# A two-layer decoder: loads of the joined attention stage issued in the experts' program, its first and last batch normalized by VectorE, its layer norm statistics in the loop taken by ScalarE

**Profiler page.** How to read it: one execution, slowest core, us unless ns; L and a number is a source line. 1 busy time by engine, 2 the same in 40 slices (tenths; PEclk the granted TensorE clock), 3 DMA queues, 4 the chain that set the end, 5 groups by cost and what they waited for, 6 DMA issues and landing times. The chain is left out here.

```text
span 2137.0 us, 38176 instructions
## 1 busy us (share of the span) xinstructions
PE 1586.4 (74%) x9306; PEld 1037.7 (49%) x9307; DVE 1345.7 (63%) x4455; ACT 851.6 (40%) x1808; POOL 832.6 (39%) x1073
## 2 busy tenths in 40 slices
PE   5978999769999957856565656565654364999994
PEld 4865555536766733433333333333332253676673
DVE  2544444344444423899999999999999815444443
ACT  1214444112222213657574757575755421222222
POOL 1331111025555533243535353535353313555554
PEclk9999999779999977887787778877766576999998
DMA  7500000321221233000000000000030052122123
GB/s 255 164 5 11 11 10 6 129 69 32 32 34 32 33 95 118 6 1 7 1 6 0 6 0 6 0 6 0 6 119 1 1 202 75 32 34 32 32 34 94
DMA packets 68007, 92.88 MB, mean 43 GB/s; under 512 B 8306, under 2 KB 60404, under 8 KB 67380
## 3 DMA queue, kind: packets, MB, share of 16 engines
q1 hardware_dynamic: 45460, 66.19, 9.1%
q0 software_dynamic: 17472, 20.50, 6.1%
q10 hardware_dynamic: 4960, 4.99, 0.8%
HBM read 70.65 MB, written 21.01 MB: 43 GB/s over the span
## 5 line engine op out<-in xcount | busy, mean ns | idle before, releaser
L1455 PE MATMUL c_t<-ident,c_prob 128*128 128x128 f32 x512 | 112.2, 358 | 315.2 <-POOL c_prob L1250 312.7
L1250 POOL TENSOR_TENSOR c_prob<-w_up,c_prob 128x512 f32<-128x512 f32 x128 | 162.6, 1270 | 440.9 <-ACT c_prob L1811 440.9
L1942 DVE MATCH_REPLACE8 w_up<-c_top,w_up 128x256 f32<-128x256 f32 x768 | 308.7, 409 | 0.3 <-issue 0.2
L2471 PE MATMUL e_u<-w_up,e_xgT 128*128 x624 | 285.5, 601 | 1.9 <-DVE e_xgT L2553 1.4
L1938 DVE MAX8 c_top<-w_up 128x8 f32<-128x256 f32 x768 | 286.3, 414 | 0.6 <-DVE c_top L1938 0.3
L2492 PE MATMUL e_yb<-w_down,e_hidT 128*128 x1248 | 282.5, 379 | 1.1 <-DVE e_hidT L2561 1.1
L2492 PEld LDWEIGHTS e_yb<-w_down,e_hidT 128*128 128x128 f32 x1248 | 231.2, 190 | 30.7 <-issue 2.5
L1455 PEld LDWEIGHTS c_t<-ident,c_prob 128*128 128x128 f32 x512 | 72.3, 177 | 357.9 <-POOL c_prob L1250 302.2
L2521 ACT ACTIVATE e_hid<-e_raw 128x512 f32<-128x512 f32 x156 | 98.3, 630 | 275.2 <-DVE e_raw L2573 275.2
L2573 DVE TENSOR_TENSOR e_raw<-e_u,r_bias_up 128x512 f32<-128x512 f32 x156 | 107.9, 691 | 154.3 <-PE e_u L2471 154.3
L1811 ACT ACTIVATE c_prob<-w_up,c_neg_max 128x256 f32<-128x256 f32 x256 | 115.9, 500 | 214.7 <-DVE w_up L1942 214.7
(11 more groups left out here) (322 smaller groups left out, 3022.9 us busy)
## 6 DMA issues: line engine op xcount, KB each, us to landing
w_up<-in_L_up SPq DMA_DIRECT2D x16, 1024.0 KB, 13.9
w_down<-in_L_down SPq DMA_DIRECT2D x16, 1024.0 KB, 12.0
r_bias_up<-in_L_b_up SPq DMA_DIRECT2D x2, 4096.0 KB, 18.7
c_cT<-in_ctxT SPq DMA_DIRECT2D x16, 256.0 KB, 2.7
x_rows<-x_all SPq DMA_DIRECT2D x2, 2048.0 KB, 8.7
sums<-x_all SPq DMA_DIRECT2D x2, 2048.0 KB, 7.7
x_all<-in_x ACTq DMA_DIRECT2D x1, 2048.0 KB, 13.2
e_bias_down<-in_L_b_down SPq DMA_DIRECT2D x2, 1024.0 KB, 4.7
```

The source lines that it names most:

```text
L1250: nc.gpsimd.tensor_tensor(prob[:, u % 2, :, :], kept[:, u % 2, :, :], prob[:, u % 2, :, :], ALU.subtract).then_inc(c_p_ready, 1)
L1455: last = nc.tensor.transpose(t_bank[:, c:c + P], prob[:, u % 2, h, kt * P:(kt + 1) * P], g.ident[:, :])
L1942: last = nc.vector.match_replace(rest[:, u % 2, h, :], top8[:, u % 2, h, r, :], src[h], NEG)
L2471: last = nc.tensor.matmul(up_bank[c][:, :], xgT[:, k, :], g.w_up[:, bass.ds(at, 512)], start=k == 0, stop=k == KC - 1)
```

**Starting point.**

- median of 3 runs: 2138.59 us (2138.45 to 2142.65)
- the profiled execution, its own time: 2138.82 us
- its span: 2137.0 us
- busy: PE / DVE / ACT / POOL: 1586.4 / 1345.7 / 851.6 / 832.6 us
- layer 0 experts' tiles: about 445 to 776 us
- joined stage: 778.6 to 1728.1 us, its batch loop 866.5 to 1701.5
- layer 1 router and placing: 1730.2 to 1788 us
- layer 1 experts' tiles and output: 1789 to 2137 us

**Computes.**

```python
x = _layernorm(x + _L0_attn_ref(x, ...))            # state-space mixer by FFT
x = _layernorm(x + _L0_xattn_ref(x, ctx, ctx, ...)) # 16 heads, causal
x = _layernorm(x + _L0_ffn_ref(x, ...))             # 8 experts, top 2
x = _layernorm(x + _L1_attn_ref(x, ...))            # 16 heads, self attention
x = _layernorm(x + _L1_xattn_ref(x, ctx, ctx, ...)) # 16 heads of 16, top 32 of 256 keys
x = _layernorm(x + _L1_ffn_ref(x, ...))             # router MLP, 8 experts, top 2

def _layernorm(x, axis=-1, eps=1e-05):
    m = jnp.mean(x, axis=axis, keepdims=True)
    v = jnp.var(x, axis=axis, keepdims=True)
    return (x - m) / jnp.sqrt(v + eps)
```

**Change tried.**

1. `load_rows(0)`, `load_rows(1)` and the three loads of `ws` are issued by SyncE inside layer 0's `expert_phase`: `ws` (it lies in the experts' up weights) when the last up-projection is done, the rows when the last scatter has landed. In the joined stage SyncE loads cT, the other six batches of rows, and `wc`; ScalarE issues nothing. GpSimd leaves the phase without waiting for the last landing.
2. In both expert phases the last tile's weight has a tile of its own, gathered before scatter(36); the last `y` goes into `xg`. `bias_down` is loaded behind the first gather, and waited for at tile 0's result.
3. Batch 0's self attention and the last batch's cross attention are normalized, added and scaled by VectorE. VectorE writes `c_xb` of batch 0 itself. The output bias is added to the last batch's rows by GpSimd ahead of its last subtraction.
4. In the loop ScalarE takes the statistics: two copies with a running sum, a product with -1/256, two squares of (y - mean) with a running sum, behind `drop` of unit 8 and of unit 11. GpSimd's variance and scaling read those.
5. The router's four weights of layer 1 are loaded in the joined stage behind the up weights. Their semaphore is cleared at the program's end; `ws` has no set of its own any more.

```diff
@@ paired_attention, SyncE @@
-                load_rows(0)
-                load_rows(1)
                 load(0)
-                for b in range(2, B):
-                    load_rows(b)
+                load_rows(sp, range(2, B))
+                wc.load(sp)
                 sp.wait_ge(k_done, B)
                 prefetch(sp, "down")
...
                 prefetch(sp, "up")
+                prefetch(sp, "router")
@@ GpSimd @@
-                def scale_rows(norm, i):
-                    norm.pool_rstd(nc, pool, i, g.minus_half)
-                    norm.pool_scale(nc, pool, i, g.x_all)
+                def scale_rows(norm, n, i):
+                    pool.wait_ge(norm.moments_ready, i + STEP)
+                    nc.gpsimd.tensor_scalar(norm.var[:, :], square[:, n, :], 1.0 / D, EPS, ALU.mult, ALU.add)\
+                        .then_inc(norm.var_ready, STEP)
...
-                s_normalize(0, 0)
-                s_normalize(0, 1)
-                s_residual(0)
-                scale_rows(s_norm, 0)
-                c_take(0)
+                s_norm.pool_rstd(nc, pool, 0, g.minus_half)
...
                 batches(pool, body)
+                pool.wait_ge(c_xb_ready, B * STEP)
+                nc.gpsimd.tensor_tensor(fold(batch_of(g.x_all, last_base), QT), fold(batch_of(g.x_all, last_base), QT),
+                                        spread(bias[:, :], QT, 1), ALU.add).then_inc(biased, 1)
                 subtract(last_base, UNITS - 1)
-                c_normalize(last_base, 0)
-                c_normalize(last_base, 1)
-                c_residual(last_base)
-                scale_rows(c_norm, last_base)
+                c_norm.pool_rstd(nc, pool, last_base, g.minus_half)
@@ ScalarE @@
-                act.wait_ge(k_loaded[1], 16)
-                ws.load(act)
-                wc.load(act)
...
+                def statistics(norm, n, i):
+                    act.wait_ge(norm.summed, i + STEP)
+                    for qt in range(QT):
+                        last = nc.scalar.activation(passed[:, n, 0, qt, :], norm.y[:, qt, :], ACT.Copy,
+                                                    accum_out=total[:, n, qt:qt + 1])
+                    last.then_inc(norm.stats_ready, STEP)
+                    act.wait_ge(norm.stats_ready, i + STEP)
+                    nc.scalar.mul(negated[:, n, :], total[:, n, :], -1.0 / D).then_inc(negated_ready[n], STEP)
+                    act.wait_ge(negated_ready[n], i + STEP - (STEP if n == 0 else 0))
+                    for qt in range(QT):
+                        last = nc.scalar.activation(passed[:, n, 1, qt, :], norm.y[:, qt, :], ACT.Square,
+                                                    bias=negated[:, n, qt:qt + 1],
+                                                    accum_out=square[:, n, qt:qt + 1])
+                    last.then_inc(norm.moments_ready, STEP)
...
                         drop(i, u)
+                        if u == 8 and following:
+                            statistics(s_norm, 0, n)
+                        if u == 11 and later:
+                            statistics(c_norm, 1, i - STEP)
...
-                projected(last_base)
@@ VectorE @@
+                def normalize(i, m, token_ready, tokens, inverse, inverse_ready, ctx, ctx_ready):
+                    dve.wait_ge(token_ready, i + (m + 1) * HALF)
+                    nc.vector.reciprocal(inverse[:, m, :], fold(tokens[:, :], NH)[:, :, DK]).then_inc(inverse_ready, HALF)
...
+                for m in range(KC):
+                    normalize(0, m, s_token_ready, s_tokens, s_inverse, s_inverse_ready, s_ctx, s_ctx_ready)
+                dve.wait_ge(s_ctx_ready, STEP)
+                nc.vector.tensor_tensor(s_norm.y[:, :, :], s_ctx[:, :, :], fold(batch_of(g.x_all, 0), QT), ALU.add)\
+                    .then_inc(s_norm.summed, STEP)
                 dve.wait_ge(bias_ps, 1)
...
-                        if u == 8 and following:
-                            s_norm.vector_moments(nc, dve, i + STEP)
-                        if u == 11 and later:
-                            c_norm.vector_moments(nc, dve, i - STEP)
 
                 batches(dve, body)
+                for m in range(KC):
+                    normalize(last_base, m, c_token_ready, c_tokens, c_inverse, c_inverse_ready, c_ctx, c_ctx_ready)
+                dve.wait_ge(c_tail_ps, B * STEP)
+                dve.wait_ge(c_norm.done, last_base)
+                dve.wait_ge(biased, 1)
+                nc.vector.tensor_tensor(c_norm.y[:, :, :], fold(j_bank[:, :], QT), fold(batch_of(g.x_all, last_base), QT),
+                                        ALU.add).then_inc(c_norm.summed, STEP)
                 c_norm.vector_moments(nc, dve, last_base)
+                c_norm.vector_scale(nc, dve, last_base, g.x_all)
@@ expert_phase, GpSimd @@
+                nc.gpsimd.tensor_copy(last_which[:, 0:1], r.results[:, last_tile:ROUTED]).then_inc(last_ready, 1)
+                nc.gpsimd.tensor_copy(last_place[:, 0:1], r.targets[:, last_tile:ROUTED]).then_inc(last_ready, 1)
+                pool.wait_ge(last_ready, 2)
+                pool.indirect_dma_start(out=last_weight[:, :], out_offset=None, in_=weight_rows[:, :],
+                                        in_offset=bass.IndirectOffsetOnAxis(ap=last_which[:, 0:1], axis=0))\
+                    .then_inc(last_loaded, 16)
+                scatter(last_tile - 2)
+                weigh(last_tile - 1)
+                scatter(last_tile - 1)
+                pool.wait_ge(y_stored, last_tile * 16)
+                pool.wait_ge(y_ready, ROUTED)
...
@@ expert_phase, SyncE @@
+                sp.wait_ge(xg_loaded, 16)
                 sp.dma_start(bias_down[:, :], b_down.broadcast_to([P, E * D])).then_inc(bias_down_loaded, 16)
-                if out is not None:
+                if out is None:
+                    sp.wait_ge(up_ps, ROUTED * CH)
+                    load_next(sp)
+                    sp.wait_ge(y_stored, ROUTED * 16)
+                    load_rows(sp, range(2))
+                else:
@@ logit_phase, SyncE @@
-                w.load(sp)
+                if r.layer == 0:
+                    w.load(sp)
```

More of the change, by code:

```diff
@@ L1044, in take, with paired_attention @@
         return self.tile[:, self.at - n:self.at]
-def paired_attention(nc, a, g, ws, wc, here, there, beyond, first, prefetch, sums):
+def paired_attention(nc, a, g, ws, wc, here, there, beyond, k_rows, k_loaded, load_rows, prefetch):
     PAIRS = 4
@@ L2765, in decoder, with load_rows @@
             twin_attention(nc, a, g, "c0", w0, cross=True, causal=True, project=True, scale=DK ** -0.5)
[L2766 removed]
+        here, there = Carve(g.w_up, 0, 6 * KC * U), Carve(g.w_up, 6 * KC * U, E * KC * U)
+        beyond, first = Carve(g.w_down, 6 * UC * D, E * UC * D), Carve(g.w_down, 0, 6 * UC * D)
+        ws = Weights(core, a, "s1", mats=(("wq", "L1_wq"), ("wk", "L1_wk"), ("wv", "L1_wv")), place=here)
+        k_rows = first.take(B * QT * D).rearrange("p (b t c) -> p b t c", b=B, t=QT)
+        k_loaded = [core.sem(f"k0_loaded{b}") for b in range(B)]
+        def load_rows(sp, which):
+            for b in which:
+                sp.dma_start(k_rows[:, b, :, :], sums[0][b * S:(b + 1) * S, :].rearrange("(t p) c -> p t c", p=P))\
+                    .then_inc(k_loaded[b], 16)
+        experts(nc, a, g, 0, x_rows[0], sums[0], weight_rows[0], None, ws.load, load_rows, None)
+        later = stack.enter_context(ExitStack())
+        w1 = Weights(Core(nc, later), a, "t1", mats=(("rw1", "L1_rw1"),), narrow=(("router", "L1_rw2"),),
+                     cols=(("rb1", "L1_rb1"),), rows=(("rb2", "L1_rb2"),))
         with ExitStack() as second:
[L2768 to L2771 removed]
             wc = Weights(Core(nc, second), a, "c1", mats=(("wq", "L1_wqT"), ("wk", "L1_wkT"),
```

87 lines of the change are left out of this document (56 added, 31 removed).

**Estimate beforehand.** VectorE's instruction stream was taken to bound the joined loop, TensorE the expert stages. Terms 15.3, 7.5, 8.2, 2.1, 1.1, 0.9 and 1.97 sum to 37.1 us: 2138.8 becomes 2101.7, or 2101.5 against the median; range 2097.5 to 2110.

**After the run.** Change in run time: -1.6%.

The changed kernel took 2104.66 us (median of four runs, 2101.11 to 2107.65), the kernel before 2138.52 beside it: ratio 0.9836, 95% interval 0.9815 to 0.9856. The profiled execution took 2102.07 us with a span of 2100.3, so 36.7 us of span are gone. The forecast was 2101.5, with a range of 2097.5 to 2110.

A forecast was written before the change was run, and what follows sets the result against it.

The forecast's parts named there:

- first rival: Seams and expert starts: joined stage starts less early, ws loads delay tile 37's gather, start gathers gain nothing; 2105.5 us, chance 0.12.
- Step 1: Joined stage's batch loop: 14 norms' statistics of 1.09 us leave VectorE for ScalarE, winning 15.3 us.
- Step 5: Layer 1's router: prefetched weights end TensorE's wait for them, winning 2.08 us.
- Step 6: Start of expert phases: first gather no longer beside bias_down's load, winning 1.1 us in layer 0, 0.9 in layer 1.
- step 2: End of expert phases: last tile's weight fetched ahead, so ScalarE starts earlier, winning 1.97 us in each layer.
- The rule on table loads: ScalarE in the loop: if Square and Exp were in different table sets, each statistics would last 7.6 us, otherwise 2.3.
- second rival: Loop: statistics hold ScalarE up through table loads or a costlier accumulator, losing the loop's 15.3 us; 2117 us, chance 0.07.
- slower end: Loop: statistics of 10.3 us or more eat all 37.1 us; at 11 us, 2149 us, chance 0.02.
- slack of 0.9 us: Layer 0's last tiles: 0.9 us to spare covers weight-gather delay from the three early weight loads.
- Step 3: Layer 0's experts to joined stage: earlier row and weight loads win 7.5 us, including layer 0's 1.97.
- Step 4: End of joined stage: last batch's work on VectorE wins 2.94 and 5.69 us, 8.2 together after a payback.
- 0.4 to be paid back: Program's end: one more semaphore set cleared there returns about 0.4 us of the 5.69 won at the joined stage's end.

The follow-up runs named there:

- e1: The changed kernel with the loop's layer-norm statistics back on VectorE and GpSimd's old scaling; 2117.86 us, ratio 0.9873.
- e3: The changed kernel with each ScalarE statistics' pair of squares done seven times more, each waiting for the one before; 2122.88 us, ratio 0.990.
- e9: The changed kernel with the end of both expert phases as before, the last tile's weight gathered behind tile 37's scatter; 2106.52 us, ratio 0.9829.
- e6: The changed kernel with the first projection's three weight loads issued by ScalarE in the joined stage, as before; 2107.16 us, ratio 0.9831.
- e4: The changed kernel with GpSimd's scaling in the loop subtracting its first operand instead of adding it; 2106.13 us, ratio 0.9807.
- e7: The changed kernel with layer 1's router weights loaded in the router's own stage, as before; 2104.21 us, ratio 0.9815.
- e8: The changed kernel with the last batch's normalization, residual and layer norm back on GpSimd and ScalarE; 2108.43 us, ratio 0.9836.
- e10: The changed kernel with bias_down's 1 MB load issued at the start of each expert phase, as before; 2105.23 us, ratio 0.9829.
- e5: The changed kernel with GpSimd again waiting for the last scatter to land at the end of an expert phase; 2100.96 us, ratio 0.9799.
- e2: The changed kernel with each ScalarE statistics' pair of squares done three times more, each waiting for the one before; 2100.41 us, ratio 0.979.

**Why the forecast came out, step by step.**

- **The total.** The span that was won in the profiled execution is 0.4 us below the forecast's sum; the median is 3.2 above the forecast, and nearer to the first rival's 2105.5. The four runs are two pairs, near 2101.6 and 2107.5, and only one of the first pair was profiled: what the second pair lost is not shown. The nearness of the total is in part luck: steps 1, 5 and 6 were mis-sized, step 2 in layer 0, and a stretch that no step named moved too.
- **Step 1, the loop: right, 1.1 us too large.** 14.2 us instead of 15.3 (e1: 13.95). VectorE stayed 98% busy, no MAX8 waits for the statistics, no table load stands in the loop. A full batch went from 107.5 to 105.45 us, 1.04 a norm: MAX8 now has gaps of 0.16 to 0.18 ahead of it twice a batch, and the first batch's wait grew from 1.17 to 1.59. The statistics took 2.2 us where 2.3 was estimated, with an instruction that the estimate didn't have: ACTIVATION_READ_ACCUMULATOR, 0.19 us behind each activation with a sum. The idle time of ScalarE ahead of unit 9's exponential was 1.45, where the forecast had it gone. It had counted only the last wait of that stretch; the timeline before has another, 1.35 us, ahead of unit 9's first small activation, and the statistics fill that one too. e3's room of 8.5 us, for 7.6 in the forecast, says the same.

```profile
1036.22 0.21 ACT L1799 ACTIVATE c_neg_max<-c_top 128x2 f32<-128x2 f32 x1 [1.35 <-DVE c_top L1938]
```

- **The rule on table loads.** ScalarE alternates copies, squares and exponentials through the loop, and no ACT_TABLE_LOAD stands between 857 and 1678 us. By the Trainium skill, ScalarE: Activation LUTs, section "Table sets: the hidden batching unit", cheap functions are fillers in every set; the trace agrees for Square beside Exp. The second rival and its slower end fall with the measured statistics of 2.2 us; e3 shows what would have been needed, 8.5 us.
- **Step 2, the tails: right in layer 1, 0.1 to 0.9 us too large in layer 0.** In layer 1 tile 38's sum to the last scatter went from 3.78 to 1.75, 2.03 for 1.97, and e9 takes it back. In layer 0 it went from 3.84 to 1.81 in the profile after, but is 1.89 to 2.64 in the others with this code, and 1.75 in e6, which has no loads of ws there. With these loads tile 37's y starts 1.7 to 2.4 us after its sum, without them 0.99, and the landing of its scatter then releases the last one. So the step counted a slack of 0.9 us as cover enough, and it was exceeded: a loss of the first rival, in small. e9 gives 2.2 to 3.2 for the part in layer 0, where its late weight would meet the same loads.
- **Step 3, the seam: right.** Memsets are what is late next, the variance stands right behind them, the projection is released by ScalarE. The gain is 8.3 in the profile after and 7.3 to 7.9 in seven others with the same code (e1 to e4, e7, e8, e10), for 7.5. The stage starts 2.23 us after the row loads, where 0.89 + 1.74 = 2.63 was taken; step 2's loss in layer 0 takes most of that back. e5 sizes GpSimd's part at 0.7, e6 that of the early weights at 3.3.
- **What the forecast left out: the prologue behind the seam.** It took the stretch from the first projection to the loop as unchanged. In the profile after it was 1.1 us longer: the first value projection lasted 3.78 us and the scores 2.09, where the same lines take 1.99 and 1.14 before and in e8. The changed code is not the reason. In e2, which has the changed prologue, the stretch lasts 75.71 us, before 75.70. And batch 0's rows (c_xb), which VectorE now writes, were ready 4 us ahead of TensorE in the timeline before:

```profile
853.39 0.62 POOL L1191 COPY c_xb<-x_all 128x512 f32<-128x512 f32 x1
...
858.13 0.66 PE L1330 MATMUL s_j<-ident,c_xb 128*128 128x128 f32 x4
```

  In the profiles of after and of e1 to e10 transposes to first selection lasts from 73.5 to 81.7 us (84.4 in e6 with its load), and the granted clock goes with it. The forecast's own warning, that TensorE's clock may differ, was put in the expert stages, where it did not matter: from the second tile's rows to tile 38's sum is 309.5 us in each layer and every profile.
- **Step 4, the end: right to 0.1 us.** 8.63 won, and e8 brings back 8.2. The 0.4 to be paid back at the program's end is not shown: from the first load of the output part to the end is 18.50 us before and 18.99 after, but 18.5 to 19.1 in the other profiles.
- **Step 5, the router: the step that was mis-sized.** 2.08 was priced by the idle time alone; measured 4.0, and 3.6 by e7 (2.9 to 3.8 against the other profiles). The term left out is TensorE's clock: the wait kept it at 0.50 for 7.5 us of products.
- **Step 6, the first gathers: mis-sized, with the wrong sign in layer 1.** The gathers gained what was said (4.2 to 3.0 and 3.84 to 3.2 us; e10 takes back 0.9 in layer 0 and 0.4 to 0.9 in layer 1). What TensorE did with it was not: in layer 0 its clock was up sooner (up(0) 5.6 us for 6.6), in layer 1 later (6.54 for 5.15, the two timelines above), and e10 shows that the load in the second gather's way is not the cause. Why the clock rises later there in some executions stays open.
- **The rivals.** Of the first one's three losses the seam's did not come, that of the loads of ws came in small (0.1 to 0.9 us, for 1 to 2), and that of the starts came in layer 1 by another way: the gather gained, the start did not.

**What to carry to other kernels.**

A wait of TensorE at the start of a stage can cost more than its length, as the router's did here: add the products behind it at the lower clock, and look there in the rows for the same instruction at two durations. Ahead of pricing a move to a less busy engine, find the point at which it would bind (here 8.5 us against 2.3) rather than its busy share. When one stretch varies by 10 us between executions, compare parts by cuts at the same instructions, since medians of few runs do not resolve parts of 1 to 3 us, and take the cuts from several profiles that share the code: one profile alone made the early loads look free and the seam 0.8 us too good.

**What the runs showed of the hardware that was not expected.**

- GpSimd's tensor_scalar on 128x256 f32 takes 558 ns with add and multiply and 1225 with subtract and multiply, on the same operands (e4). Here the negated mean, needed by ScalarE anyway, gives it for nothing; it doesn't count in this loop.
- An activation that adds up its output is followed by a separate instruction of 0.19 us on ScalarE, of which 0.09 shows in the start of the next.
- TensorE's granted clock over the prologue, in kernels whose code there is the same, averaged from 0.67 to 0.77 from one profiled execution to the next, and the length of that stretch went from 81.7 to 73.5 us.
